# Earlier first query part and value groups, three head buffers, and padded sums in the third attention

### What does this kernel compute?

```python
x = x + ln(attn0(ln(x)))      # 2048 tokens, 16 heads of 8, full softmax attention, plus rel_table[k - q] bias
x = x + ln(ffn0(ln(x)))       # latent attention (4 heads of 32, shared keys), then top-2 of 8 experts + shared
x = x + ln(attn1(ln(x)))      # rotary, 16 heads of 8, each query sees itself and the 64 tokens before
x = x + ln(ffn1(ln(x)))       # 128 -> 512 -> 128 with dequantised weights, SiLU

def attn1(x):
    q, k, v = split(x @ w_attn.T)              # 16 heads of 8
    scores = rot(q) @ rot(k).T / sqrt(8), masked to 0 <= i - j <= 64
    return (softmax(scores) @ v).reshape(T, 128) @ w_proj.T
```

### What does the change do?

Six parts, all in one edit. (1) The order of projecting and storing is k0, q0, k1, k2, k3, q1, q2, q3 (before: all keys, then all queries); the load of head 0's queries waits only for q0's stores. (2) The third and fourth value groups are multiplied ahead of the branch on the flag, no longer between the first scores and the second; the branch tests the opposite flag, and what follows the loop stands in both branches. (3) The narrow loop has three head buffers, cut from the same tiles. (4) The queries items read a copy of the own columns that is contiguous, and stand one step earlier. (5) In the window attention the values are kept padded with zeros to 32 columns per head, so that the four groups of heads add up in one 128 x 128 sum per tile of queries: one reciprocal and one product per tile and one matmul for the projection. The norms are multiplied before the biases. (6) The filler matmuls change: 14 to 7 before the norms, 4 + 4 to 4 around the projections, 20 to 29 before the last stage.

```diff
+PARTS_ORDER = ((0, 0), (1, 0), (0, 1), (0, 2), (0, 3), (1, 1), (1, 2), (1, 3))
...
+        safe_k = [SK[0][:, 0:BANK], SK[1][:, 0:BANK], SK[0][:, BANK:HALF]]
+        safe_q = [SQ[0][:, :], SQ[1][:, :], SK[1][:, BANK:HALF]]
...
-            sp.wait_ge(s_scr, 10 * 16)
-            for i in range(2):
-                load_heads(i)
+            sp.wait_ge(s_first, 2 * 16)
+            load_heads(0, keys=False)
+            sp.wait_ge(s_scr, 8 * 16)
+            load_heads(0, queries=False)
+            load_heads(1)
...
-                    sp.wait_ge(f_st, 2 * STEPS * (i - 1))
+                    if i >= buffers:
+                        sp.wait_ge(f_st, 2 * STEPS * (i + 1 - buffers))
...
+            values_of(2)
+            values_of(3)
...
                 scores_until(1)
-                if first_values:
-                    values_of(2)
-                    values_of(3)
                 scores_until(3)
...
-                    last = T_.matmul(bk[0:KN, 0:NT], WQ3[:, KN * h:KN * (h + 1)], own_columns, start=True, stop=True)
+                    last = T_.matmul(bk[0:KN, 0:NT], WQ3[:, KN * h:KN * (h + 1)], XT[:, BANK:BANK + NT], start=True, stop=True)
...
+                        def weights(kind, tile, j):
+                            return stripes[:, g, :] if kind else vwin[:, tile, 4 * g + j, :]
+
+                        def same_tile(kind, bk, stop):
+                            for j in range(4):
+                                last = T_.matmul(banks[32 * j:32 * (j + 1), bk, 0:P], weights(kind, a + 1, j), same[:, P * j:P * (j + 1)], start=(g == 0), stop=stop)
+                            return last
+
+                        for kind, bk in enumerate(WINDOW_SUMS[a]):
+                            if g < 3:
+                                same_tile(kind, bk, False)
+                            for j in range(4):
+                                T_.matmul(banks[32 * j:32 * (j + 1), bk, 0:WIN], weights(kind, a, j), before[:, WIN * j:WIN * (j + 1)], start=False, stop=False)
+                            if g == 3:
+                                last = same_tile(kind, bk, True)
+                    last.then_inc(w_pv, 1)
...
-                for g in range(4):
-                    last = T_.matmul(banks[:, WINDOW_OUT, P * a:P * (a + 1)], yturned[a][:, P * g:P * (g + 1)], wproj[:, g, :], start=(g == 0), stop=(g == 3))
-                last.then_inc(w_proj, 1)
+                    T_.matmul(banks[:, WINDOW_OUT, P * a:P * (a + 1)], yturned[a], wproj[:, :], start=True, stop=True).then_inc(w_proj, 1)
...
-                keep_warm(20, banks[:, 1, :])
+                    keep_warm(29, banks[:, 1, :])
...
-            for n, (a, first, end) in enumerate(((0, 0, 2), (0, 2, 4), (1, 0, 2), (1, 2, 4))):
...
+            for a in range(QT):
+                sums, weights = WINDOW_SUMS[a]
+                dve.wait_ge(w_pv, a + 1)
+                link(v.reciprocal(winv[a], banks[:, weights, 0:P]))
+                v.tensor_tensor(yturned[a], banks[:, sums, 0:P], winv[a], ALU.mult).then_inc(w_y, 1)
```

More of the change, by code:

```diff
@@ L45 @@
 FIRST_WEIGHTS = 7
-WEIGHT_LOADS = 16
+WEIGHT_LOADS = 15
 OWN = TOK // CORES
@@ L68 @@
 HALFKEYS = SPAN // 2
-WINDOW_SUMS = (((4, 5), (4, 5), (6, 7), (6, 7)), ((0, 1), (0, 1), (2, 3), (2, 3)))
+WINDOW_SUMS = ((4, 5), (0, 1))
 WINDOW_PROBS = ((3, 3, 4, 4), (5, 5, 6, 6))
-WINDOW_OUT = 4
+WINDOW_OUT = 6
 VA = D0 + 1
@@ L87, in _carried @@
         first = RUNS * (g + 1)
-        places = [(0, 11), (1, 4), (1, 6)] + ([(1, n) for n in (7, 8, 10, 11)] if g == 0 else []) + ([] if g == 0 else [(1, n) for n in (8, 9, 10, 11)])
+        places = ([(0, 11), (1, 3), (1, 5)] + [(1, n) for n in (6, 7, 9, 10)] if g == 0 else [(0, 11), (1, 4), (1, 6)]) + ([] if g == 0 else [(1, n) for n in (8, 9, 10, 11)])
         places += [(run, step) for run in ((2, 3, 4) if g == 0 else (2, 3)) for step in (7, 8, 9, 10)]
@@ L226, in four_blocks @@
         wide = sb("wide", [1, 1], I32)
+        narrow = sb("narrow", [1, 1], I32)
         row_max = sb("row_max", [P, C])
@@ L287, in four_blocks @@
         flat_x, flat_xn, flat_o, flat_v = (t[:, :, :].rearrange("p c e -> p (c e)") for t in (X, XN, O, V))
+        vwin = flat_ring[:, 4 * OWN:4 * OWN + T * H1 * 32].rearrange("p (t h r) -> p t h r", t=T, h=H1)
         wsame, wbefore = (flat_xn, flat_v), flat_o
-        yturned = [flat_x[:, BANK * a:BANK * (a + 1)] for a in range(QT)]
-        winv = flat_x[:, BANK * QT:BANK * (QT + 1)]
+        yturned = [flat_x[:, P * a:P * (a + 1)] for a in range(QT)]
+        winv = [flat_x[:, P * (QT + a):P * (QT + a + 1)] for a in range(QT)]
         wsquares = flat_x[:, BANK * 3:BANK * 3 + NT].bitcast(BF16).rearrange("p (z n) -> p z n", z=2)
@@ L329, in four_blocks @@
                                                         sem("general_max_turned"), sem("general_max_rows"), sem("general_max_stored"))
-        f_load = [sem(f"head_loaded{b}") for b in range(2)]
+        f_load = [sem(f"head_loaded{b}") for b in range(3)]
         w_load = [sem(f"general_head_loaded{b}") for b in range(2)]
@@ L431, in store_parts @@
                 for n, (part, ready) in enumerate(((main_part[k], s_main), (low_part[k], s_dd))):
-                    sp.wait_ge(ready, NQ * k + q + 1)
+                    sp.wait_ge(ready, PARTS_ORDER.index((k, q)) + 1)
                     sp.dma_start(q_parts[:, :, n, at] if k else k_parts[:, q, n], part[:, at]).then_inc(done, 16)
-            for q in range(NQ):
-                store_parts(0, q, s_scr)
-            store_parts(1, 0, s_scr)
+            for k, q in PARTS_ORDER[0:NQ + 1]:
+                store_parts(k, q, s_first if k else s_scr)
             def query_rows(h, first, n):
@@ L476, in _ @@
             weights += [(cols[:, :], part_ofin), (order[:, :], order_c.partition_broadcast(P)), (ebias_sb[:, :], ebias.partition_broadcast(P)),
-                        (cos[:, :], cos_c), (sin[:, :], sin_c), (masks[:, :, :, :], masks_c), (near[:, :], near_c), (wproj[:, :, :], wproj_in)]
+                        (cos[:, :], cos_c), (sin[:, :], sin_c), (masks[:, :, :, :], masks_c), (near[:, :], near_c)]
             assert len(weights) == WEIGHT_LOADS
@@ L481, in _, with loop_loads @@
             too_wide = sp.value_load(wide[0:1, 0:1], min_val=0, max_val=1)
-            def loop_loads(load):
+            def loop_loads(load, buffers):
                 for i in range(2, PASSES):
@@ L505, in loop_loads @@
                         sp.wait_ge(s_bias, 1)
-                    if 0 <= i - FIRST_WEIGHTS < WEIGHT_LOADS // 2:
-                        for n in range(2 * (i - FIRST_WEIGHTS), 2 * (i - FIRST_WEIGHTS) + 2):
+                    if i == FIRST_WEIGHTS - 1:
+                        for j in range(4):
+                            sp.dma_start(wproj[32 * j:32 * (j + 1), :], wproj_in[32 * j:32 * j + D1].rearrange("d g e -> g d e")).then_inc(s_wproj, 16)
+                    if 0 <= i - FIRST_WEIGHTS <= WEIGHT_LOADS // 2:
+                        for n in range(2 * (i - FIRST_WEIGHTS), min(2 * (i - FIRST_WEIGHTS) + 2, WEIGHT_LOADS)):
                             sp.dma_start(*weights[n]).then_inc(s_w, 16)
@@ L589, in _ @@
             pe.wait_ge(s_w0, 16)
-            project("k", 0, 1)
+            project(0, 1)
             turn_x(2)
-            project("k", 1, 1)
+            project(0, 0)
             turn_x(3)
[L594 to L598, removed]
+            for q in range(1, NQ):
+                project(q, 1)
+            for q in range(1, NQ):
+                project(q, 0)
             def values_of(g):
@@ L658, in scores @@
                     rows_of = slice(ROWS * (2 * x_ + y), ROWS * (2 * x_ + y + 1))
-                    last = T_.matmul(banks[:, 2 * (m % 3) + y, :], SK[b][rows_of, P * s:P * (s + 1)].bitcast(F32R), SQ[b][rows_of, :].bitcast(F32R),
+                    last = T_.matmul(banks[:, 2 * (m % 3) + y, :], safe_k[b][rows_of, P * s:P * (s + 1)].bitcast(F32R), safe_q[b][rows_of, :].bitcast(F32R),
                                      start=True, stop=True)
@@ L795, in bias_step, with main_loop @@
                     last.then_inc(s_bias, 1)
-            def main_loop(scores, tile_of, first_values=False):
+            def main_loop(scores, tile_of):
                 sent = [0]
@@ L846, in _ @@
+            pe.wait_ge(s_wide, 1)
+            safe = pe.value_load(narrow[0:1, 0:1], min_val=0, max_val=1)
+            with pe.If(safe):
+                main_loop(scores, lambda s, j: STEPS * j + s)
+                behind_loop()
+            with pe.Else():
                 pe.wait_ge(s_vd, 2)
@@ L868, in _ @@
                 main_loop(general_scores_of, lambda s, j: 2 * s + j // 2 + C // 2 * (j % 2))
[L869 to L890, removed]
@@ L893, in _ @@
[L893 to L931, removed]
@@ L932, in _ @@
-            pe.wait_ge(l_free, H2 * T)
-            latent_product(n + 2 + H2 * T, ("values", g), banks[:, 6, :])
-            pe.wait_ge(l_rows, 2)
-            pe.wait_ge(e_keys, NQ)
```

(180 more changed lines are left out.)

335 lines of the change are left out of this document (258 added, 77 removed).

### What does the profiler show before the change?

How to read it: one execution, slowest core, us unless ns; L and a number is a source line. 1 busy time by engine, 2 the same in 40 slices (tenths; PEclk the granted TensorE clock), 3 DMA queues, 4 the chain that set the end, 5 groups by cost and what they waited for, 6 DMA issues and landing times.

```text
span 650.7 us, 11614 instructions; the slowest of 8 cores (638.2 to 650.7 us)
## 1 busy us (share of the span) xinstructions
PE 591.3 (91%) x4667; PEld 218.4 (34%) x4667; DVE 403.7 (62%) x854; ACT 514.9 (79%) x600; POOL 32.4 (5%) x36
## 2 busy tenths in 40 slices
PE   2679899899999899999999999999999899879974
PEld 1332234232332222333322233333233344446453
DVE  5510236775547798846369884636989657378363
ACT  3659799899998699999999999999999753312423
POOL 4340000000100000001000000100000010000000
PEclk9979799999999799999999999999999999999998
DMA  7655135452221222222222222222222000000000
GB/s 220 204 139 137 59 104 161 122 130 66 82 73 44 85 79 83 67 65 84 66 80 75 83 72 65 81 67 82 68 89 72 2 1 1 1 2 1 1 4 10
DMA packets 25932, 47.59 MB, mean 73 GB/s; under 512 B 2864, under 2 KB 5168, under 8 KB 25744
## 3 DMA queue, kind: packets, MB, share of 16 engines
q1 hardware_dynamic: 25584, 46.51, 24.8%
q10 hardware_dynamic: 288, 0.26, 0.1%
HBM read 42.24 MB, written 4.52 MB: 72 GB/s over the span
## 4 chain that ended last, share of the span: by engine, by line
PE 31%; ACT 15%; issue 12%; DVE 9%; POOL 1%; POOLq 0%; DVEq 0%
PE banks L687 14%; ACT ring L1237 14%; PE banks L659 10%; DVE stats L1384 1%; DVE XF L1847 1%; PE banks L724 1%; PE banks L563 1%; PE banks L753 1%; POOL rstd L1362 1%; PE banks L1076 1%; DVE XT L1794 1%; DVE XNo L1420 0%; DVE mv L1387 0%; DVE latent_q L1519 0%; PE banks L1000 0%
## 5 line engine op out<-in xcount | busy, mean ns | idle before, releaser
L1237 ACT ACTIVATE ring<-banks 128x1024 f32<-128x1024 f32 x488 | 453.6, 1078 | 31.6 <-PE banks L659 30.2
L687 PE MATMUL banks<-ring,VAUG 128*32 128x512 f32 x1952 | 263.5, 612 | 0.0
L659 PE MATMUL banks<-head_q,head_k 32*128 32x512 f32 x1024 | 173.2, 500 | 20.9 <-DMA head_q<-q_parts 11.5
L659 PEld LDWEIGHTS banks<-head_q,head_k 32*128 32x128 f32 x1024 | 74.3, 184 | 189.5 <-ACT ring L1237 119.3
L687 PEld LDWEIGHTS banks<-ring,VAUG 128*32 128x32 f32 x1952 | 38.8, 109 | 60.8 <-issue 53.7
L1256 ACT ACTIVATE ring<-banks 128x640 f32<-128x640 f32 x32 | 20.8, 701 | 21.6 <-PE banks L880 21.6
L1362 POOL TENSOR_TENSOR rstd<-spread,minus_half 128x4 f32<-128x4 f32 (+1 forms) x13 | 12.9, 995 | 470.2 <-DVE spread L1396 470.2
L1665 DVE COPY acc_sb<-banks 128x512 f32<-128x512 f32 x24 | 16.6, 690 | 31.4 <-PE banks L687 31.4
L1522 DVE TENSOR_REDUCE group_max<-banks 128x1 f32<-128x512 f32 x36 | 24.9, 692 | 17.1 <-PE banks L753 16.3
L1674 DVE TENSOR_REDUCE added<-banks 128x108 f32<-128x432 f32 (+1 forms) x24 | 13.3, 553 | 24.5 <-PE banks L724 24.5
L1182 ACT ACTIVATE dev<-spread 128x4 f32<-128x4 f32 (+2 forms) x10 | 2.0, 203 | 28.0 <-DVE spread L1396 22.3
(11 more groups left out here) (299 smaller groups left out, 627.3 us busy)
## 6 DMA issues: line engine op xcount, KB each, us to landing
head_k<-k_parts SPq DMA_DIRECT2D x64, 256.0 KB
head_q<-q_parts SPq DMA_DIRECT2D x64, 256.0 KB
eT<-in_table SPq DMA_DIRECT2D x1, 1536.0 KB, 11.4
eT<-in_ew SPq DMA_DIRECT2D x4, 384.0 KB, 6.7
X<-in_x SPq DMA_DIRECT2D x4, 256.0 KB, 5.9
k_parts<-KP SPq DMA_DIRECT2D x4, 256.0 KB, 3.2
k_parts<-XN SPq DMA_DIRECT2D x4, 256.0 KB, 3.3
q_parts<-QP SPq DMA_DIRECT2D x4, 256.0 KB, 6.7
```

The lines of the kernel that those rows point to most:

```text
L659: last = T_.matmul(banks[:, 2 * (m % 3) + y, :], SK[b][rows_of, P * s:P * (s + 1)].bitcast(F32R), SQ[b][rows_of, :].bitcast(F32R), start=T ...
L687: last = T_.matmul(banks[32 * j:32 * (j + 1), 6 + r % 2, part], VAUG[:, tile, h // RUN, first:first + 32], held[j // 2][:, BANK * (j % 2) ...
L1237: A.activation(ring[:, u % RING, 2 * BANK * x_:2 * BANK * (x_ + 1)].rearrange("p (a n) -> p a n", a=2), banks[:, 2 * (m % 3):2 * (m % 3) + ...
```

### How long did it take before?

| | us |
|---|---|
| median of 3 runs (lowest to highest) | 653.32 (652.25 to 658.02) |
| profiled execution | 652.51 |
| its span on the slowest core (all: 638.2 to 650.7) | 650.7 |
| busy TensorE / ScalarE / VectorE | 591.3 / 514.9 / 403.7 |
| 28.0 to 36.5 us: TensorE busy 0.00, granted clock | 0.70 |
| 36.5 to 42.0 us: granted clock | 0.54 |
| 150 to 545 us: TensorE busy 385.41, ScalarE 366.36, clock | 0.99 |
| 638.0 to 643.2 us: TensorE busy 4.01, granted clock | 0.67 |
| window attention: value matmuls begin, last ends | 618.61, 628.0 |

### What was predicted before the run?

TensorE and ScalarE nearly fill the first attention's loop, so only shared standstills and the serial stages behind can give time. Start 6.5, buffer 2.0, window attention 6.5, filler 1.5: 653.3 - 16.5 = 636.8 us, range 630.5 to 644.

### Faster or slower?

Change in run time: -3.1%.

| | before | after |
|---|---|---|
| median, us (lowest to highest) | 653.32 (652.25 to 658.02) | 634.34 (633.19 to 634.79) |
| span of the slowest core, all cores | 650.7, 638.2 to 650.7 | 631.0, 626.7 to 631.0 |

The kernel is faster: the ratio of after to before is 0.9689, 95% interval 0.963 to 0.9748. In a few executions the cores of one die show a lower granted clock and the time is 2 to 7% longer (667.93 us for the kernel before); they are left out of every time and median here.

The account below looks back on a forecast made before the run.

Parts of the forecast that it names:

- the start: Start of the first attention's loop: earlier first scores and moved value groups, 6.5 us; with the third buffer's 2.0, 8.5.
- the queries items: Small items riding in the attention loop: placing them earlier was said to add nothing worth counting.
- The window attention: Third attention, behind the loop: fewer, narrower reciprocals and fewer matmuls bring the statistics near 625 us, 6.5 us earlier.
- The filler: Last stage's matmuls: longer filler holds TensorE's full clock, granted at only 0.67 before; 1.5 us.
- first scores 4 us earlier: Loop start: storing the first query group second sends head 0's loads out earlier; first scores at 32.5 instead of 36.55 us.
- the value groups: Two value groups between the first scores and the third move into the wait for head 0's loads: 2.5 us more.
- the third buffer: First attention's loop: a third head buffer can take away the other two DMA waits, 2.9 us; 2.0 counted.
- the key load of head 0: Loop start: with less queued in front, this load was to go out about 1 us earlier.
- such crowding: Way to a slower kernel: earlier transfers crowd each other, longer TensorE program stalls in fetches, about 18 us: 655; slower 0.02.

### Why was the prediction right, and where its terms were not?

The forecast of 636.8 us, 16.5 us less than before, stands beside a measured 634.34. The direction and the total held. Two terms of the sum did not, the start (8.5 us forecast, 3.0 measured) and the queries items (nothing forecast, 5.1 measured); that they made up for each other is luck.

The main cause of the outcome is no single part. Three groups of edits carry most of it, each measured by putting it back: the queries items of the second attention, which ride in the loop, 5.1 us (639.45), the window attention's sums 3.9 us (638.27), the start 3.0 us (637.34). By the mean of all cores, which varies less from run to run, the three are 5.4, 3.7 and 2.4 us. Two smaller parts were read from the traces alone: the norms ahead of the biases with less filler, 1.9 us on the mean of the cores, and the longer filler, 1.1 us. That is 15.0 of 19.0 us.

- **The window attention: right in kind, a little large.** The forecast had the statistics behind it 6.5 us earlier, because four chained reciprocals of 1.76 us became two of 0.96 and the matmuls fell from 192 and 8 to 128 and 2. The stages up to the last projection fell by 1.9 + 4.7 = 6.6 us on the mean. The forecast missed what it gave back: zeroing 1,536 columns of padded values on GpSimd fell on three VectorE operations of a serial chain, which took 1.63 for 0.68 us, and the stage around them became 1.2 us longer. With the old sums and no zeroing they took 0.68 us. So 5.4 us were gained on the mean, for 6.5 forecast.
- **The filler: right, a little large.** 1.5 us forecast, 1.1 measured on the mean and 1.3 between the two slowest cores: the eight matmuls of the last stage fell from 3.58 to 1.99 us, and the granted clock there from 0.67 rose to 1.00, its upper level of 2.4 GHz. No run put the filler back alone.
- **The queries items: the step that failed.** The forecast said that they "add nothing worth counting" and read no row of the stretch. They were the largest term of all. Before, each of the four items was 1.53 us of TensorE time (two overlapping matmuls of 0.85 us, the operand gathered at a stride of 128 elements) in a loop where TensorE and ScalarE are both nearly full, and ScalarE idled 0.7 to 0.95 us behind each, where it idles 0.3 us now. Then their work on VectorE delayed the piece of scores that VectorE takes instead of ScalarE: TensorE stood 2.0 us on every core, and on some cores ran the next pieces at the clock's lower level (granted 0.50; 0.79 us for a score piece that takes 0.50). With contiguous columns a matmul takes 0.52 us. With only the stride put back the kernel took 636.20 us, with the old steps too 639.45: 1.9 us for the stride and 3.3 us for the steps, which are those of the first group's keys and values items as well. The Trainium skill, page "SBUF — State Buffer", section "Door 1: The DMA port swizzle", says that accesses which cross to a new 16-byte line each time pay a penalty; the two durations, 0.85 and 0.52 us, agree.
- **The start: right in kind, too large.** Forecast: first scores 4 us earlier, the value groups 2.5, the third buffer 2.0, together 8.5. Put back together they cost 3.0. One step of it failed outright: the key load of head 0 was to go out 1 us earlier, and was issued at 28.6 us for 28.2 on the mean of the cores, since five stored groups still lie ahead of it (the last store is issued at 24.14 us on the slowest core, before at 23.88). Only the query load gained, 4.1 us, and TensorE now waits for the keys. So the first scores came 2.6 us earlier on the mean (32.7 to 37.2 us by core). The third and fourth value groups alone, put back between the first scores and the second, cost nothing (634.47 us), partly because a core that starts sooner waits longer for the queries of head 2, the third pass (2.5 us on the mean, 1.4 with the groups back). What the new order of parts and its two conditions are worth alone was not tried.
- **The third buffer: worth nothing, not 2.0 us.** With two buffers the kernel took 634.56 us. The third let head 2's loads, head 3's and a megabyte of weights be issued one behind another, head 2's queries took 7.7 us to land on the slowest core and TensorE waited up to 5.6 us. With two buffers they took 4.8 us on the core looked at and the wait was at most 0.3 us on all. That the loads behind are what slowed it is read from these two traces; no run moved the weights alone. The forecast had such crowding only as its way to a slower kernel.
- **Mean and slowest core.** The forecast added terms of the slowest core. Over all executions the cores' mean fell by 16.3 us (645.6 to 629.3); the rest is that the cores stand closer, the slowest 4.6 us above the mean before and 2.7 after (1.5 to 3.9 in its single executions). No run shows which edit brings them closer: with the queries items put back the slowest core is again 2.7 us above the mean, with the other parts put back 3.2 to 3.8. The 4.0 us of the 19.0 that are left are not put down to one edit, and whether the start and the items cost more together than apart was not tried.

What stays open: why SyncE issued head 2's first load 5.9 to 9.4 us after the last store of the query parts, with no wait in the trace. The kernel before has a gap of 5.2 to 9.6 us there too, but its load has to wait for the scores of the first pass as well.

### What carries over to other kernels?

Where two engines are full side by side, price whatever rides along in their loop, also the shape of its operands: the place and the operands of four small items were worth 5.1 us here, more than all that was done about the exposed wait at the start that catches the eye (3.0). Do not add up terms of a start without asking which transfer ends the wait: 8.5 us forecast in three terms were 3.0. An extra buffer gave nothing here, where its first load went out hardly sooner and together with other bulk transfers. And work moved to an idle engine needs a look at who works beside it at that moment.

### What did the runs show of the hardware?

- An fp32 matmul of 384 columns whose moving operand is gathered at a stride of 128 elements took 0.85 us, with the columns adjacent 0.52 us (medians of eight).
- GpSimd's memset of 128 x 1536 (1.38 us) and three VectorE tensor-scalar operations of 128 x 128 in SBUF: 1.63 us together for 0.68 alone. The two that began beside the memset took 1.38 and 1.24 us, the third 0.27, and all ended 0.33 us after the memset. The Trainium skill, page "SBUF — State Buffer", section "Who interferes with whom", says that tensor_scalar in its two-port mode and a GpSimd instruction exclude each other for a whole instruction; the trace agrees in that VectorE stood until the memset had ended, and does not show VectorE's mode.
- One execution of one kernel, the same program on every core: TensorE's wait for head 0's loads was 3.1 us on one core and 5.9 us on another, a difference of 2.8 us, about what all edits of the start together were worth (3.0).
